# Attention with scores and values issued two slots at a time, and five places for the exponentials

## The chip, the cores and the metric

The kernel runs on one NeuronCore of a Trainium2 chip. It is one program that computes a graph attention network and then a transformer block (self-attention and a mixture of experts) on 1250 nodes. The metric is the device time of one execution in microseconds.

## What is computed

The change touches only the self-attention of the transformer block. Cut to that, the reference is:

```python
# x: [1, 1250, 768], 12 heads of 64
qkv = (x @ Wqkv).reshape(B, T, 3, H, HD)
q, k, v = (qkv[:, :, 0], qkv[:, :, 1], qkv[:, :, 2])
scores = jnp.einsum('bqhd,bkhd->bhqk', q, k) * jnp.float32(HD) ** (-0.5)
attn = jax.nn.softmax(scores, axis=-1)
out = jnp.einsum('bhqk,bkhd->bqhd', attn, v).reshape(B, T, D)
return out @ Wproj
```

Everything is computed in pairs of float16 numbers, a high and a low part, so that the result has nearly the precision of float32.

## The kernel before

Function `attend` takes the 12 heads as six pairs. A pair has 30 **slots** (`SLOTS`): three blocks of 418, 416 and 416 queries times ten tiles of 128 keys (the last has 98). Slot n passes through the engines like this:

- TensorE, `scores(n)`: for each of the two heads two matmuls with 128x128 weights (lines 2204 and 2205) into one of two sets of PSUM banks, chosen by n % 2. It waits until the exponentials of slot n-2 have been taken, since they free the set.
- ScalarE: the exponential of both heads into `work` (line 2039, two instructions), then the high part `p_hi` (line 2048), then whatever job of the plan belongs to slot n.
- VectorE or GpSimd: the low part `p_lo` = `work` - `p_hi` (`split_weights` at line 1903, or line 1982). `pools(n)` says which: GpSimd has three of four slots while the maxima below run, otherwise one of three, and in the last pair every odd one.
- TensorE, `values(n)`: ten matmuls with 128x64 weights, six for the values (line 2218, output in `ACC`) and four for the denominators (line 2223, output in `DEN`). The two heads write the two halves of the partitions.

`work`, `p_hi` and `p_lo` are rings with `RING` places. Once per block of ten slots ScalarE copies the denominators (`copy_den`, at k = 2, between the exponential and the high part) and makes the high part of the output (`finish_hi`, k = 5); VectorE copies the sum (`copy_acc`, k = 2), takes the reciprocal and multiplies (`finish_value`, k = 3, lines 1931 and 1934), and makes the low part of the output (`finish_lo`, k = 7).

Beside pair i the slots carry the **jobs** that prepare pair i + 1, in the order of `plan`: 6 `qk` jobs (18 matmuls each, one in each of slots 0 to 5; ScalarE and then VectorE empty the bank, lines 2006, 2008, 2080, 2082), 60 `max` jobs (one matmul, line 2183, whose maximum per query VectorE takes, line 2094), 5 `v` jobs (36 matmuls of 128 columns, then ScalarE, line 2013, and VectorE, line 2087; in slots 7, 9, 11, 13, 15) and 3 `row` jobs, which need all the maxima (line 2189, emptied at lines 2018 and 2098). Jobs have two PSUM banks in turn, so TensorE may start job j only once VectorE is done with job j-2. VectorE also makes the low part of the projection weights (`split`, line 2064) after the jobs of slots 9, 13 and 19.

Every engine has its own written-out order and never looks past an instruction that waits. In slot n TensorE has: `scores(n+1)`, the first two jobs of slot n, `values(n-2)`, the other jobs of slot n. ScalarE has: exponential of n, high part of n, jobs of n. VectorE has: low part of n (where it is VectorE's) and the steps of k, jobs of n, `split`.

Of the kernel before, what the change touches and what calls it, by code (L numbers as in the profile page):

```python
# [19 lines left out]
F32, F16, BF16, I32, U16 = DT.float32, DT.float16, DT.bfloat16, DT.int32, DT.uint16  # L20
# [4 lines left out]
P = 128  # L25
# [16 lines left out]
PAIRS = ATT_HEADS // 2  # L42
# [5 lines left out]
WIDE = 2 * -(-N // 6)  # L48
# [4 lines left out]
def rows(t):  # L53

    return P if t < NT - 1 else LAST
# [7 lines left out]
def sbuf(nc, scope, name, shape, dtype, side=None):  # L63
    return scope.enter_context(nc.sbuf_tensor(name, shape, dtype, side=side))
# [86 lines left out]
class EdgeCount:  # L151
# [8 lines left out]
    SLOTS = 4  # L160
# [916 lines left out]
class EdgeWeights:  # L1077
# [9 lines left out]
    SLOTS = 6  # L1087
# [425 lines left out]
def aggregate_nodes(nc, s, attention, source02, offsets_b, h_hi, h_lo, x_dram, bias, x1, x1_dram, z2, xt, gain,  # L1513
# [6 lines left out]
    units = [(0, (at, min(256, N - at))) for at in range(0, N, 256)]  # L1520
    RING = z2.shape[1]
    EARLY_TILES = 6
    xt_hi, xt_lo = xt
    with ExitStack() as scope:
# [90 lines left out]
        def _(dve):  # L1615
# [37 lines left out]
            def twice(t):  # L1653
                if t >= RING:

                    dve.wait_ge(turned, 2 * (t - RING) + 2)
                dve.tensor_scalar(z2[:, t % RING, :], x1[:, t, :], moments[:, t, 0:1], factor[:, t, 1:2], ALU.subtract,
                                  ALU.mult).then_inc(normed_twice, 1)
# [78 lines left out]
        def _(pe):  # L1737
            turns = {(7, 0): (0,), (7, 1): (1, 2), (8, 0): (3, 4), (8, 1): (5, 6), (9, 0): (7, 8), (9, 1): (9,)}

            def turn(t):  # L1740
                pe.wait_ge(normed_twice, t + 1)
                for b in range(2):
# [3 lines left out]
                    for c in range(3 * b, 3 * b + 3):  # L1746
                        ins = pe.transpose(s.ps[b][:, (c - 3 * b) * P:(c - 3 * b + 1) * P],
                                           z2[:, t % RING, c * P:(c + 1) * P], s.ident[:, :])
                    ins.then_inc(turned, 1)
# [31 lines left out]
def attend(nc, s, xt, w_qkv, w32, w_loaded, out_hi, out_lo):  # L1781
# [13 lines left out]
    SLOTS = len(BLOCKS) * NT  # L1795
# [3 lines left out]
    todo = [[("qk", m, g)] for m in range(2) for g in range(3)]  # L1799
    QK_JOBS = len(todo)  # L1800
    maxima_jobs = [("max", hd, t, *BLOCKS[g], g) for hd in range(2) for t in range(NT) for g in range(3)]
    MAX_SLOTS = SLOTS - QK_JOBS - 4
    V_TILES = 2
    V_AT = (1, 3, 5, 7, 9)
    for n in range(MAX_SLOTS):
        count = -(-len(maxima_jobs) // (MAX_SLOTS - n))
        todo.append([maxima_jobs.pop(0) for _ in range(count)])
        if n in V_AT:
            todo[-1].insert(0, ("v", 2, V_AT.index(n)))
    todo += [[], [("row", 0)], [("row", 1), ("row", 2)], []]  # L1810
    later = [job for slot_jobs in todo for job in slot_jobs]
    JOBS = len(later)
    plan = [[later.index(job) for job in slot_jobs] for slot_jobs in todo]
# [15 lines left out]
        return max(n for n, job in enumerate(jobs_of[i]) if job[0:2] in kinds or job[0:1] in kinds)  # L1829
    SPLIT_SLOTS = {9: 0, 13: 1, 19: 2}  # L1830
    THIRD_SPLIT = 4
    RING = 4
    with ExitStack() as scope:
        sb = lambda name, shape, dtype: sbuf(nc, scope, f"a_{name}", shape, dtype)
        sem = lambda name: semaphore(nc, scope, f"a_{name}")
# [6 lines left out]
        greatest = sb("greatest", [P, 2, NT], F32)  # L1842

        stack = sb("stack", [P, NT, P], F16)
        work = sb("work", [P, RING, 2, 512], F32)
        p_hi = sb("p_hi", [P, RING, 2, 512], F16)
        p_lo = sb("p_lo", [P, RING, 2, 512], F16)
        inverse = sb("inverse", [P, 512], F32)
        value = sb("value", [P, 2, 512], F32)
        warm = sb("warm", [P, 1], F32)  # L1850
        slots_zeroed = sem("slots_zeroed")
        zeroed = sem("zeroed")
# [28 lines left out]
        def pools(n):  # L1881

            i, r = divmod(n, SLOTS)
            if i == PAIRS - 1:
                return n % 2 == 1
            return r % 4 != 0 if QK_JOBS <= r < QK_JOBS + MAX_SLOTS else r % 3 == 2

        def job_bank(i, n):
            return s.ps[n % LEAD_BANKS] if i == 0 else s.ps[6 + (i * JOBS + n) % 2]
# [254 lines left out]
        def _(pe):  # L2144
            xt_hi, xt_lo = xt

            def job(i, n):
                kind, *what = jobs_of[i][n]
                bank = job_bank(i, n)
                if i >= 1:  # L2150

                    pe.wait_ge(job_dve, i * JOBS + n - 1)
                elif n >= LEAD_BANKS:

                    pe.wait_ge(job_dve, n - LEAD_BANKS + 1)
                if kind == "qk":
                    m, g = what
                    w = WIDTH[g]
                    if g == 0:
                        pe.wait_ge(w_lo_ready, 3 * i + m + 1)  # L2160
                    for k in range(DC):
                        cols = slice(g * 512, g * 512 + w)
                        ins = pair_product(pe, bank[:, 0:w], w_hi[:, m, k, :], w_lo[:, m, k, :], xt_hi[:, k, cols],
                                           xt_lo[:, k, cols], k == 0, k == DC - 1)
                elif kind == "v":
                    g = what[1]
                    if g == 0:
                        pe.wait_ge(w_lo_ready, 3 * i + 3)
                    for t in range(V_TILES * g, V_TILES * (g + 1)):
                        for k in range(DC):  # L2170
                            nodes = slice(t * P, (t + 1) * P)
                            ins = pair_product(pe, bank[:, (t % V_TILES) * P:(t % V_TILES + 1) * P], xt_hi[:, k, nodes],
                                               xt_lo[:, k, nodes], w_hi[:, 2, k, :], w_lo[:, 2, k, :], k == 0,
                                               k == DC - 1)
                elif kind == "max":
                    hd, t, at, w, g = what
                    if i == 0:

                        pe.wait_ge(job_dve, 1 + max(lead.index(("qk", 0, t // 4)), lead.index(("qk", 1, g))))
                    elif n == QK_JOBS:  # L2180

                        pe.wait_ge(job_dve, i * JOBS + QK_JOBS)
                    ins = pe.matmul(bank[0:rows(t), 0:w], q1[:, i % 2, hd, t * P:t * P + rows(t)],  # L2183
                                    k1[:, i % 2, hd, at:at + w], start=True, stop=True)
                else:
                    g, = what
                    pe.wait_ge(maxima_ready, 5 * i + 5)
                    for t in range(4 * g, min(4 * g + 4, NT)):
                        ins = pe.matmul(bank[:, (t % 4) * P:(t % 4 + 1) * P], stack[:, t, :], s.ident16[:, :],
                                        start=True, stop=True)  # L2190
                ins.then_inc(job_product, 1)

            def scores(n):
                i, b, k, at, w, r = slot(n)
                if n % SLOTS == 0:

                    pe.wait_ge(job_dve, (i + 1) * JOBS)
                if n >= 2:

                    pe.wait_ge(exp_ready, n - 1)  # L2200
                for hd in range(2):
                    out = s.ps[2 * (n % 2) + hd][0:r, 0:w]
                    keys = slice(k * P, k * P + r)
                    pe.matmul(out, k1[:, i % 2, hd, keys], q1[:, i % 2, hd, at:at + w], start=True, stop=False)  # L2204
                    ins = pe.matmul(out, k2[:, i % 2, hd, keys], q2[:, i % 2, hd, at:at + w], start=False, stop=True)  # L2205
                ins.then_inc(scores_ready, 1)

            def values(n):
                i, b, k, at, w, r = slot(n)
                wait_lo(pe, n)  # L2210
                if k == 0 and n >= NT:

                    pe.wait_ge(acc_copied, n // NT)
                    pe.wait_ge(den_copied, n // NT)
                for v, p, first, last in ((v_hi, p_hi, True, False), (v_hi, p_lo, False, False), (v_lo, p_hi, False, True)):
                    for hd in range(2):
                        dims = slice(hd * HD, (hd + 1) * HD)
                        pe.matmul(ACC[dims, 0:w], v[0:r, i % 2, k, dims], p[0:r, n % RING, hd, 0:w],
                                  start=(first and k == 0), stop=(last and k == NT - 1))
                for p, first in ((p_hi, True), (p_lo, False)):  # L2220
                    for hd in range(2):
                        dims = slice(hd * HD, (hd + 1) * HD)
                        ins = pe.matmul(DEN[dims, 0:w], s.ones16[0:r, 0:HD], p[0:r, n % RING, hd, 0:w],
                                        start=(first and k == 0), stop=(not first and k == NT - 1))
                ins.then_inc(pv_done, 1)
# [1 line left out]
            for n in range(JOBS):  # L2227
                job(0, n)
            scores(0)
            for n in range(PAIRS * SLOTS):  # L2230
                i = n // SLOTS
                if n + 1 < PAIRS * SLOTS:
                    scores(n + 1)

                todo_now = plan[n % SLOTS] if i + 1 < PAIRS else []
                for j in todo_now[0:2]:
                    job(i + 1, j)
                if n >= 2:
                    values(n - 2)
                for j in todo_now[2:]:  # L2240
                    job(i + 1, j)
            values(PAIRS * SLOTS - 2)
            values(PAIRS * SLOTS - 1)
# [845 lines left out]
```

## Time and profile before

| | us |
|---|---|
| median of three executions | 2090.97 (2089.36 to 2094.51) |
| the profiled execution | 2090.64 |
| its span from first to last instruction | 2088.6 |
| self-attention in it, first `scores` to last `values` | 1130.3 to 1715.5 |

The profile has five compute queues: PE (TensorE), PEld (its weight loads), DVE (VectorE), ACT (ScalarE) and POOL (GpSimd). Names are those of the program, without its buffer numbers. In the names below `bank` is PSUM. A row of the timeline has the start in us, the duration in us, the engine, line and operation, output and input, how many instructions it merges, and in brackets how long the engine was idle before it and what released it. Durations of matmuls overlap each other, so that their cost is read from start to start.

### The profile page before, as it was taken

What the parts mean: (1) busy time and instruction counts of PE and PEld (TensorE: products, weight loads), DVE (VectorE), ACT (ScalarE), POOL (GpSimd) and SP (SyncE); (2) the same over time, 40 slices, a digit from 0 to 9 for tenths busy, and PEclk for the clock granted to TensorE, in tenths of its full rate; (3) what the DMA queues carried; (4) which work ended last, traced back from release to release, by engine and by line L of the source; (5) the groups of instructions that cost most, each with busy time, mean ns of one, the idle gap of its engine ahead of it and who ended that gap; (6) DMA issues with size and microseconds to landing.
All of it is one profiled execution on the core that took longest, in us unless ns stands there. A gap on an engine that the chain in (4) does not pass through costs nothing. (4 is left out here: it accounts for less than half of the span.)

```text
span 2088.6 us, 32087 instructions
## 1 busy us (share of the span) xinstructions
PE 1743.7 (83%) x11746; PEld 985.5 (47%) x11747; DVE 1309.2 (63%) x2373; ACT 1081.0 (52%) x1887; POOL 649.3 (31%) x733
## 2 busy tenths in 40 slices
PE   4889785999998799779638999999999989528995
PEld 2444343555554466545315545454545435315563
DVE  8778777777774322496337667777767756636424
ACT  4675436777783200264403665666666783235432
POOL 7887102433341100042110333333333441230004
PEclk9999996999999799889769999999999998769998
DMA  4011100011111621030160000000000002388537
GB/s 160 1 41 41 25 14 23 17 33 34 34 33 50 195 80 37 1 113 38 69 232 16 24 8 16 8 16 9 9 1 2 1 6 94 140 319 275 200 118 274
DMA packets 88537, 146.66 MB, mean 70 GB/s; under 512 B 14866, under 2 KB 57106, under 8 KB 88384
## 3 DMA queue, kind: packets, MB, share of 16 engines
q1 hardware_dynamic: 82400, 118.21, 17.0%
q0 software_dynamic: 5984, 26.39, 3.8%
q8 instruction: 98, 1.61, 0.3%
q14 instruction: 55, 0.45, 0.1%
HBM read 91.13 MB, written 53.44 MB: 69 GB/s over the span
## 5 line engine op out<-in xcount | busy, mean ns | idle before, releaser
L1982 POOL TENSOR_TENSOR a_p_lo<-a_work,a_p_hi 128x416 f16<-128x416 f32 (+3 forms) x220 | 216.6, 1009 | 442.9 <-ACT a_p_hi L2048 442.9
L2094 DVE TENSOR_REDUCE a_maxima<-bank 128x1 f32<-128x418 f32 (+3 forms) x360 | 195.7, 584 | 27.0 <-PE bank L2183 24.1
L1170 POOL TENSOR_TENSOR x<-g_work,g_p_hi 128x416 f16<-128x416 f32 (+1 forms) x120 | 122.3, 1039 | 278.5 <-ACT g_p_hi L1164 277.8
L2039 ACT ACTIVATE a_work<-bank 128x416 f32<-128x416 f32 (+2 forms) x360 | 165.8, 513 | 50.0 <-PE bank L2205 49.1
L2048 ACT ACTIVATE a_p_hi<-a_work 128x832 f16<-128x832 f32 (+2 forms) x180 | 161.6, 898 | 5.2
L2183 PE MATMUL bank<-a_k,a_q 128*128 128x418 f16 (+3 forms) x360 | 110.5, 353 | 63.4 <-DVE a_k L2082 36.0
L75 PE MATMUL bank<-g_p_hi,h_hi 128*128 128x416 f16 (+1 forms) x480 | 163.4, 340 | 0.0
L76 PE MATMUL bank<-x,h_hi 128*128 128x416 f16 (+1 forms) x480 | 162.9, 339 | 0.0
L77 PE MATMUL bank<-g_p_hi,h_lo 128*128 128x416 f16 (+1 forms) x480 | 162.8, 339 | 0.0
L258 POOL TENSOR_SCALAR h_hi<-e_iota,e_table 125x128 f16<-125x128 f16 x240 | 154.0, 660 | 15.6 <-PE bank L469 15.5
L2204 PE MATMUL bank<-a_q,a_k 128*128 128x416 f16 (+2 forms) x360 | 124.7, 346 | 8.4 <-DVE a_q L2098 8.4
L75 PE MATMUL bank<-p_w_hi,p_x_hi 128*128 128x384 f16 (+1 forms) x320 | 105.6, 330 | 21.9 <-DMA p_x_lo<-hidden_lo 21.9
L2205 PE MATMUL bank<-a_q,a_k 128*128 128x416 f16 (+2 forms) x360 | 123.5, 343 | 0.0
L76 PE MATMUL bank<-p_w_lo,p_x_hi 128*128 128x384 f16 (+1 forms) x320 | 105.5, 330 | 0.0
L77 PE MATMUL bank<-p_w_hi,p_x_lo 128*128 128x384 f16 (+1 forms) x320 | 105.5, 330 | 0.0
L2183 PEld LDWEIGHTS bank<-a_k,a_q 128*128 128x128 f16 (+1 forms) x360 | 35.5, 100 | 139.5 <-DVE a_maxima L2094 71.0
L285 ACT ACTIVATE h_lo<-e_iota,e_table 125x241 f16<-125x241 f16 x240 | 95.8, 488 | 5.5 <-DVE e_table L341 5.5
L1903 DVE TENSOR_TENSOR a_p_lo<-a_work,a_p_hi 128x832 f16<-128x832 f32 (+1 forms) x70 | 72.0, 1028 | 42.0 <-ACT a_p_hi L2048 41.7
L1152 DVE SCALAR_TENSOR_TENSOR g_work<-g_work,CT 128x832 f32<-128x832 f32 (+3 forms) x85 | 89.8, 1057 | 2.0 <-ACT g_work L1146 1.2
L1164 ACT ACTIVATE g_p_hi<-g_work 128x832 f16<-128x832 f32 (+3 forms) x85 | 69.0, 813 | 40.8 <-PE bank L77 29.4
L1476 DVE CUSTOM_DVE_ANT_0 p_product<-bank,p_att 128x384 f32<-128x384 f32 (+1 forms) x40 | 20.7, 555 | 104.5 <-ACT h_hi L1450 104.1
L2803 POOL DMA_INDIRECT arena<-slot_out,slot_of x20 | 22.8, 1138 | 203.5 <-POOLq L2799 197.7
(365 smaller groups left out, 4786.3 us busy)
## 6 DMA issues: line engine op xcount, KB each, us to landing
x_w<-in_L_ffn_W SPq DMA_DIRECT2D x48, 384.0 KB, 4.9
slot_rows<-a_stack SPq DMA_DIRECT2D x2, 5184.0 KB, 23.8
x_row<-slot_rows SPq DMA_DIRECT2D x27, 384.0 KB, 4.4
slot_out<-x_y SPq DMA_DIRECT2D x27, 384.0 KB, 2.6
qkv_w<-in_L_ffn_Wqkv SPq DMA_DIRECT2D x18, 384.0 KB, 3.5
p_w<-in_L_gnn_W SPq DMA_DIRECT2D x4, 1536.0 KB, 6.8
w<-in_L_gnn_W SPq DMA_DIRECT2D x16, 384.0 KB, 6.0
p_x_hi<-hidden_hi POOLq DMA_DIRECT2D x4, 1024.0 KB, 7.8
```

The lines of the kernel that those rows point to most:

```text
L75: pe.matmul(out, lhs_hi, rhs_hi, start=first, stop=False)
L76: pe.matmul(out, lhs_hi, rhs_lo, start=False, stop=False)
L77: return pe.matmul(out, lhs_lo, rhs_hi, start=False, stop=last)
L258: pool.tensor_scalar(self.src_slots(g)[:, j, :], self.iota[0:TILE_E, 0:P], self.table[0:TILE_E, g, 1, j:j + 1], None, ALU.is_equal).then_i ...
L1170: ins = pool.tensor_tensor(self.lo[:, u % 2, k + i, 0:w], work[:, i, :], self.hi[:, u % 2, k + i, 0:w], ALU.subtract)
L1982: ins = pool.tensor_tensor(p_lo[0:r, n % RING, hd, 0:w], work[0:r, n % RING, hd, 0:w], p_hi[0:r, n % RING, hd, 0:w], ALU.subtract)
L2039: ins = act.activation(work[0:r, n % RING, hd, 0:w], s.ps[2 * (n % 2) + hd][0:r, 0:w], ACT.Exp, scale=scale)
L2048: act.activation(p_hi[0:r, n % RING, :, 0:w], work[0:r, n % RING, :, 0:w], ACT.Copy).then_inc(hi_ready, 1)
L2094: ins = dve.tensor_reduce(maxima[0:rows(t), hd * NT + t, g:g + 1], bank[0:rows(t), 0:w], AX.X, ALU.max)
L2183: ins = pe.matmul(bank[0:rows(t), 0:w], q1[:, i % 2, hd, t * P:t * P + rows(t)], k1[:, i % 2, hd, at:at + w], start=True, stop=True)
L2204: pe.matmul(out, k1[:, i % 2, hd, keys], q1[:, i % 2, hd, at:at + w], start=True, stop=False)
L2205: ins = pe.matmul(out, k2[:, i % 2, hd, keys], q2[:, i % 2, hd, at:at + w], start=False, stop=True)
```

## The change

TensorE's loop takes two slots n and n + 1 in one iteration (n even). With `here` the jobs of slot n and `there` those of slot n + 1 its order becomes: first job of `here`, `scores(n+2)`, the rest of `here`, `scores(n+3)`, the first two jobs of `there`, `values(n-2)`, `values(n-1)`, the rest of `there`. The orders of the other engines stay as they are. The rings get five places instead of four, and are WIDE = 418 columns wide in place of 512. The plan ends with two empty slots in place of one, so the 60 `max` jobs lie in 19 slots (6 to 24: four in each of the first three, three in the others) in place of 20 with three each, and the `row` jobs move one slot ahead, to slots 26 and 27.

```diff
-    MAX_SLOTS = SLOTS - QK_JOBS - 4
+    MAX_SLOTS = SLOTS - QK_JOBS - 5
...
-    todo += [[], [("row", 0)], [("row", 1), ("row", 2)], []]
+    todo += [[], [("row", 0)], [("row", 1), ("row", 2)], [], []]
...
-    RING = 4
+    RING = 5
...
-        work = sb("work", [P, RING, 2, 512], F32)
-        p_hi = sb("p_hi", [P, RING, 2, 512], F16)
-        p_lo = sb("p_lo", [P, RING, 2, 512], F16)
-        inverse = sb("inverse", [P, 512], F32)
-        value = sb("value", [P, 2, 512], F32)
+        work = sb("work", [P, RING, 2, WIDE], F32)
+        p_hi = sb("p_hi", [P, RING, 2, WIDE], F16)
+        p_lo = sb("p_lo", [P, RING, 2, WIDE], F16)
+        inverse = sb("inverse", [P, WIDE], F32)
+        value = sb("value", [P, 2, WIDE], F32)
...
             scores(0)
-            for n in range(PAIRS * SLOTS):
+            scores(1)
+            for n in range(0, PAIRS * SLOTS, 2):
                 i = n // SLOTS
-                if n + 1 < PAIRS * SLOTS:
-                    scores(n + 1)
-
-                todo_now = plan[n % SLOTS] if i + 1 < PAIRS else []
-                for j in todo_now[0:2]:
+                here, there = (plan[n % SLOTS], plan[n % SLOTS + 1]) if i + 1 < PAIRS else ([], [])
+                for j in here[0:1]:
+                    job(i + 1, j)
+                if n + 2 < PAIRS * SLOTS:
+                    scores(n + 2)
+                for j in here[1:]:
+                    job(i + 1, j)
+                if n + 3 < PAIRS * SLOTS:
+                    scores(n + 3)
+                for j in there[0:2]:
                     job(i + 1, j)
                 if n >= 2:
+
                     values(n - 2)
-                for j in todo_now[2:]:
+                    values(n - 1)
+                for j in there[2:]:
                     job(i + 1, j)
             values(PAIRS * SLOTS - 2)
             values(PAIRS * SLOTS - 1)
```

## Rows read from the trace of the kernel before

**Rows 1.** Busy time of each engine over the span, from the page.
```profile
PE 1743.7 (83%) x11746; PEld 985.5 (47%) x11747; DVE 1309.2 (63%) x2373; ACT 1081.0 (52%) x1887; POOL 649.3 (31%) x733
```
**Rows 2.** Windows of pairs two, four, five and six: stretch, length, busy us by engine, granted clock, DMA.
```profile
1235.20:1342.10 106.90, 99.29 (x778) 52.12 (x778) 75.83 (x123) 67.91 (x120) 37.85 (x38) 0.98 0.04 12
...
1447.60:1553.00 105.40, 97.70 (x778) 51.67 (x779) 75.62 (x123) 67.92 (x120) 37.86 (x38) 1.00 0.02 5
1553.00:1656.60 103.60, 97.60 (x778) 51.68 (x778) 72.52 (x120) 65.98 (x117) 36.87 (x38) 1.00 0.01 1
1656.60:1715.50 58.90, 57.36 (x450) 25.41 (x450) 28.55 (x27) 54.67 (x97) 30.59 (x32) 1.00 0.00 1
```
**Rows 3.** Windows of the fourth pair: jobs of slots 0-5, 6-15, 16-25, 26-29.
```profile
1449.38:1480.02 30.64, 30.44 (x194) 15.44 (x193) 17.35 (x28) 17.17 (x32) 4.34 (x5) 1.00 0.00 1
1480.02:1517.81 37.79, 35.30 (x353) 21.28 (x352) 27.45 (x46) 22.89 (x42) 16.96 (x17) 1.00 0.04 12
1517.81:1545.41 27.60, 23.94 (x172) 11.08 (x171) 24.61 (x39) 19.70 (x34) 13.64 (x14) 1.00 0.00 1
1545.41:1554.82 9.41, 8.06 (x68) 3.90 (x66) 6.22 (x12) 8.20 (x15) 2.92 (x4) 1.00 0.01 2
```
**Rows 4.** Timeline of PE at the end of the last pair.
```profile
1705.61 0.35 PE L2204 MATMUL bank<-a_q,a_k 128*128 128x416 f16 x1
...
1706.41 0.37 PE L2218 MATMUL bank<-a_p_hi,a_v_hi 128*64 128x416 f16 x2
...
1707.41 0.35 PE L2204 MATMUL bank<-a_q,a_k 128*128 128x416 f16 x1
...
1710.06 0.37 PE L2218 MATMUL bank<-a_p_hi,a_v_hi 128*64 128x416 f16 x2
...
1710.96 0.36 PE L2218 MATMUL bank<-a_p_hi,a_v_hi 128*64 128x416 f16 x2
```
**Rows 5.** Timeline of PE and DVE in slots 19 and 20 of the fourth pair.
```profile
1527.30 0.35 PE L2183 MATMUL bank<-a_k,a_q 128*128 128x416 f16 x1
...
1527.69 0.59 DVE L2094 TENSOR_REDUCE a_maxima<-bank 128x1 f32<-128x416 f32 x1 [0.37 <-PE bank L2183]
...
1528.19 0.52 PE L2183 MATMUL bank<-a_k,a_q 128*128 128x418 f16 x2
1528.19 0.95 DVE L2064 SCALAR_TENSOR_TENSOR a_w_lo<-qkv_w,a_w_hi 128x768 f16<-128x768 f32 x1
...
1528.64 0.37 PE L2218 MATMUL bank<-a_p_hi,a_v_hi 128*64 128x416 f16 x2
...
1529.06 1.02 DVE L1903 TENSOR_TENSOR a_p_lo<-a_work,a_p_hi 128x832 f16<-128x832 f32 x1
...
1529.99 1.08 DVE L2094 TENSOR_REDUCE a_maxima<-bank 128x1 f32<-128x418 f32 x2
```
**Rows 6.** Timeline of DVE around the reciprocal of slot 23, and the matmul behind it.
```profile
1536.45 2.74 DVE L1931 RECIPROCAL a_inverse<-a_inverse 128x416 f32<-128x416 f32 x1
1539.23 0.59 DVE L1934 TENSOR_TENSOR a_value<-a_value,a_inverse 128x416 f32<-128x416 f32 x1
1539.74 1.62 DVE L2094 TENSOR_REDUCE a_maxima<-bank 128x1 f32<-128x418 f32 x3
...
1540.38 0.35 PE L2183 MATMUL bank<-a_k,a_q 128*128 128x416 f16 x1 [2.42 <-DVE a_maxima L2094]
```
**Rows 7.** Timeline of PE and ACT around the first `qk` job of the fourth pair.
```profile
1453.77 0.38 PE L77 MATMUL bank<-fxt_hi,a_w_lo 128*128 128x512 f16 x1
...
1454.19 0.59 ACT L2006 ACTIVATE a_q<-bank 64x512 f16<-64x512 f32 x1 [3.84 <-PE bank L77]
...
1455.40 0.93 ACT L2039 ACTIVATE a_work<-bank 128x418 f32<-128x418 f32 x2
```
**Rows 8.** Timeline of PE: first matmul of a `v` job, and the matmul behind it.
```profile
1483.74 0.22 PE L75 MATMUL bank<-a_w_hi,fxt_hi 128*128 128x128 f16 x1
...
1485.75 0.34 PE L2183 MATMUL bank<-a_k,a_q 128*128 128x418 f16 x1
```

## The prediction

> **What bounds the kernel now.** The page comes first: TensorE is busy for 83% of the span and VectorE for 63% [rows 1]. That is a mean over stages, and the change touches only self-attention, so the windows by pair come next. A pair that carries the next one's jobs takes 103.6 to 106.9 us, with TensorE busy for 97.6 to 99.3 and a granted clock of 0.98 to 1.00 [rows 2]. The last pair carries no jobs and takes 58.9, with TensorE busy for 57.4 and ScalarE for 54.7: two engines are full there [rows 2]. The fourth pair cut by kind of job then shows where TensorE isn't alone. With `qk` jobs it is full (30.44 of 30.64). In the last maxima VectorE has the higher load (24.61 of 27.60 against 23.94) [rows 3]. So three engines are near their limit, each somewhere.
>
> **What is saved.** I read TensorE from start to start. Slots of the last pair repeat every 1.80 us, with 0.80 from scores to values and 1.00 from values to scores; values directly behind values take 0.90 [rows 4]. Four score matmuls cost 0.70 (0.89 from a `max` matmul over one scores to the next `max`, less 0.18 for the first) [rows 5]. So a change from 128x128 weights to 128x64 and back costs about 0.21 per round trip. One round trip per two slots saves 15 x 0.21 = 3.15 us in a pair, wherever TensorE sets the pace. The Trainium skill ("TensorEngine Tiling (Array Packing)", Key Properties) says that a switch of tiling mode drains the array, and this trace agrees with its 0.21; by that rule alone the change would be a gain, which is the first rival.
>
> **What is added: ScalarE in front of the second scores.** `scores(n+3)` needs the exponential of n+1, and ScalarE takes that only after it has emptied the job of n. Before, that job was followed by values, another scores and another job. Now the job of slot n (`here`) stands directly ahead of the two scores. For a 512-column `qk` job, counted from its last matmul: the copies start after 0.42, the exponential after 1.63 and ends at 2.56 [rows 7], TensorE goes on at some 2.63. On its own it would be there at 0.22 + 0.70 = 0.92. Wait 1.70, at n = 0 and 4. The 256-column job at n = 2 has shorter copies (estimate 0.8 for both, from 1.21 at 512): about 1.3. The `row` job at n = 26 has one copy fewer, so 1.1. At n = 28 the two `row` jobs of slot 27 stand between ScalarE's exponentials of 27 and 28: I add 1.1 there. The Trainium skill ("TensorE: Matmul & The Clock Gate", part 1) calls the queues of ScalarE and VectorE strictly first in, first out, which speaks against the change: without that order the waits of this part would be nil, with it they are as summed here.
>
> So slots 0 to 5: before 30.64 [rows 3], minus 0.63 and a small old wait of 0.25, plus 1.7 + 1.3 + 1.7, gives 34.4.
>
> **What is added: VectorE idle during two values.** There are two job banks. VectorE starts 0.39 (0.37 when idle) after a `max` matmul; maxima follow each other at 0.52 (three in 1.62); TensorE may start the next matmul on a bank 0.64 after that bank's maximum started (1539.74 to 1540.38) [rows 5, 6]. Call the matmuls M, the scores S, the values V. M costs 0.18, S 0.71, M to V 0.26, V V then M 1.91.
>
> Slots 18 and 19, nothing else on VectorE: M1 0, S 0.18, M2 0.89, M3 would be at 1.07 but M1's maximum starts only at 0.71, behind that of the M before it, so 1.35; S 1.53, M4 2.24, M5 2.42, V V 2.68, M6 4.59, next M1 4.77. Without a wait it would be 4.49. Before, a slot took 1.80 + 3 x 0.18 = 2.34, two 4.68. So more than the round trip saved is used up by the 0.28 of wait. And during V V VectorE has at most two maxima, 1.03 of work in 2.0 us.
>
> The idle time is not where VectorE has other work. All its work of an even slot (low part 0.93, `copy_acc` 0.5 as an estimate from a maximum of the same width, and `split` 0.87 after odd slots [rows 5]) lies between M6 and M1, and delays M3 one for one. Before, a slot hid about 0.7 of such work (2.34 less three maxima, 1.62). Work of an odd slot, between M3 and M4, is hidden up to 1.3. With M3's wait taken as 0.28 + W (or W where a `v` job went before, or a little less):
> slots 16 (0.93): 5.39; 18: 4.77; 20 (0.87 + 0.93 = 1.80): 6.57; 22 (0.5, and the reciprocal with its product, 3.29 [rows 6], in slot 23, of which 1.94 shows): 7.21; 24 (0.93, three maxima): 4.86. Sum 28.8 for slots 16 to 25, where 27.60 were [rows 3]. The long wait of 2.42 shrinks, the short ones grow.
>
> Slots with a `v` job (2.01 us [rows 8]) in `there`: S and V V and six M come to 6.49. After V V now stand three M in a row (M5, M6, next M1) on two banks, so M1 starts 1.01 after M5 in place of 0.35: 0.66 of wait. Slots 10 and 14, each behind a `split`: 6.49 + 0.66 + 0.84 = 7.99; slot 12 (0.5 + 0.93): 8.55, and its reciprocal in slot 13 hides behind the `v` job; slot 8 with seven M: 8.57; slot 6 with eight M, four in a row: 8.50, and 0.3 for the last `qk` job. Sum 41.9 for slots 6 to 15, where 37.79 were [rows 3] (three more maxima lie there, 0.5 of the difference).
>
> Slots 26 to 29: three columns of work, 4.25 + 1.1 and 3.41 + 1.1, 9.9 against 9.41 [rows 3].
>
> **Costed at nothing.** The ring of five: no wait for a ring place shows, and the two-slot order needs about one place more. The narrower rings: same element counts per instruction; a changed stride could cost or save a few ns in each of 180 ScalarE and low-part instructions, at most 1 us either way. The first iterations: same instructions. What lies behind attention shifts as a whole.
>
> **The last pair.** ScalarE is busy for 54.67 of 58.90 [rows 2] and has no wait to give. The 3.15 of TensorE buys nothing; ScalarE starts it behind the `row` jobs and gets a longer way back: +1.2.
>
> **Sum.** A pair: 34.4 + 41.9 + 28.8 + 9.9 = 115.0 against 105.4, +9.5. Four of them +38. The fifth has no `split` (3 x 0.87 less): 112.4 against 103.6, +8.8. With +1.2: +48. The profiled execution took 2090.64, 0.3 below the median of 2090.97, so 2139.
>
> **Rivals.**
> *Only the drains.* If scores and jobs were early enough everywhere, five pairs would keep 3.15 each and the last nothing: -15.8, 2075. For it: TensorE is the fullest engine of all [rows 2]. Against it: the order on ScalarE. It decides from the point where the new waits of a pair stay under 3.15 us; I count over 12.
> *ScalarE's waits without VectorE's.* Maxima as before less the drains: a pair -3.15 + 4.7 + 1.1 - 0.2 = +2.4, in all +13, 2104. It needs VectorE to hide 0.93 between M6 and M1.
> *VectorE's without ScalarE's.* 9.5 less 4.7 and 1.1 is +3.7 a pair, +20 with the last pair, 2111. It needs the exponential of n+1 to be taken before the job of n is emptied, which the code doesn't do.
> *The clock falls as well.* The second pair took 1.5 longer than the fourth at the same work, with a granted clock of 0.98 against 1.00 [rows 2]. With waits in each iteration there are more chances: one or two such losses a pair add 7 to 15; I take 12, 2151.
> *The drain isn't saved* (the gap belongs to each first value matmul): +16, 2155. Rows 4 speak against it: values behind values show no gap.
>
> **How the numbers follow.** Forecast 0.56, clock 0.11, drain not saved 0.03, VectorE alone 0.08, ScalarE alone 0.09, and a mixture of small hidings that ends above 2097 counts with these two. Only the drains 0.10, and 0.03 that gain and loss cancel. The range 2103 to 2156 holds all but the rival on the other side and the tie. 0.3% is 6.3 us, about what a measurement here can tell from no change. Faster 0.10, same 0.03, slower 0.87.
>
> **What would show it.** In the fourth pair: waits of TensorE for ScalarE's exponential at line 2204, three of 1.3 to 1.7 and one of 1.1; waits at line 2183 for VectorE's maxima in nearly each iteration, 0.3 to 2.1; VectorE idle for about 1 us behind each V V; values behind values at 0.90; and windows of 34, 42, 29 and 10. Wrong it would be if the waits for exponentials are missing, or if the pair with its jobs takes less than 105.

## The result: slower by 3%, and by more than forecast

The changed kernel takes 2156.0 us (median of four executions, 2150.8 to 2157.6), the kernel before 2092.7 beside it. The ratio is 1.030, with a 95% interval of 1.028 to 1.033. The profiled execution took 2157.57 with a span of 2155.7, so 66.9 more than the one before. The forecast was 2139, that is +48, in a range of 2103 to 2156.

The page answers to [rows 1]. TensorE works as long as before, in more time:
```profile
PE 1742.6 (81%) x11746; PEld 991.4 (46%) x11747; DVE 1314.7 (61%) x2378; ACT 1076.6 (50%) x1887; POOL 647.4 (30%) x723
```
The windows of pairs two, four, five and six, cut at the second scores of a pair. ([rows 2] are cut at the first scores: a full pair comes out the same, but the last pair is 1.8 shorter by this cut, 57.1 in place of 58.9.)
```profile
1247.45:1366.93 119.48, 99.10 (x779) 53.25 (x779) 77.06 (x125) 67.07 (x120) 38.09 (x36) 0.97 0.04 11
...
1486.39:1605.86 119.47, 99.09 (x778) 53.26 (x779) 77.09 (x125) 67.08 (x120) 38.09 (x36) 0.97 0.02 4
1605.86:1718.56 112.70, 95.74 (x778) 52.31 (x778) 73.18 (x122) 64.89 (x117) 36.75 (x36) 1.00 0.00 1
1718.56:1780.50 61.94, 55.71 (x456) 27.15 (x456) 28.83 (x28) 54.74 (x97) 30.64 (x32) 1.00 0.00 1
```
Pair four is 14.0 longer, pair five 9.1 (8.8 were forecast). The granted clock is 0.97 against 1.00 in pair four. The work is the same, so TensorE's busy time should have shrunk by the saved round trips, as it did in pair five (97.6 to 95.7), and yet it rose from 97.7 to 99.1. The fourth pair by kind of job, from the first job matmul of one iteration to that of another, answers to [rows 3]:
```profile
1489.09:1523.95 34.86, 30.27 (x194) 15.56 (x193) 18.39 (x31) 17.56 (x32) 4.00 (x5) 1.00 0.00 0
1523.95:1566.35 42.40, 35.02 (x354) 21.62 (x354) 28.03 (x46) 22.59 (x43) 17.73 (x16) 1.00 0.04 11
1566.35:1599.06 32.71, 26.01 (x167) 11.99 (x168) 26.46 (x42) 18.41 (x31) 14.61 (x14) 0.90 0.00 1
1599.06:1608.56 9.50, 7.80 (x68) 4.09 (x67) 4.20 (x7) 8.52 (x15) 1.75 (x2) 1.00 0.01 2
```
The forecasts were 34.4, 41.9, 28.8 and 9.9. Three of the four hold within 0.5; slots 16 to 25 miss by 3.9, and there the clock is at 0.90.

**The waits for ScalarE** stand where they were expected. Timeline of PE and ACT at the first `qk` job of pair four (it answers to [rows 7]):
```profile
1492.77 0.38 PE L77 MATMUL bank<-fxt_hi,a_w_lo 128*128 128x512 f16 x1
1492.98 0.34 PE L2204 MATMUL bank<-a_q,a_k 128*128 128x418 f16 x1
...
1493.18 0.59 ACT L2006 ACTIVATE a_q<-bank 64x512 f16<-64x512 f32 x1 [4.17 <-PE bank L77]
...
1493.79 0.59 ACT L2008 ACTIVATE a_q<-bank 64x512 f16<-64x512 f32 x1
1494.40 0.93 ACT L2039 ACTIVATE a_work<-bank 128x418 f32<-128x418 f32 x2
...
1495.39 0.35 PE L2204 MATMUL bank<-a_q,a_k 128*128 128x418 f16 x1 [1.53 <-ACT a_work L2039]
```
The second scores start 2.62 after the job's last matmul (2.63 forecast). The other waits are 1.10, 1.53 and, behind the `row` jobs, 0.93 and 0.48.

**The maxima.** Timeline of PE, DVE and POOL in slots 20 to 22, which answers to [rows 5]:
```profile
1569.61 0.37 PE L2218 MATMUL bank<-a_p_hi,a_v_hi 128*64 128x416 f16 x2
...
1570.52 0.34 PE L2218 MATMUL bank<-a_p_hi,a_v_hi 128*64 128x416 f16 x2
...
1571.88 2.15 DVE L2094 TENSOR_REDUCE a_maxima<-bank 128x1 f32<-128x416 f32 x4 [0.95 <-PE bank L2183]
...
1576.51 2.62 POOL L1982 TENSOR_TENSOR a_p_lo<-a_work,a_p_hi 128x416 f16<-128x416 f32 x2 [2.85 <-ACT a_p_hi L2048]
...
1576.64 0.59 DVE L2094 TENSOR_REDUCE a_maxima<-bank 128x1 f32<-128x416 f32 x1 [1.25 <-PE bank L2183]
1577.15 1.15 DVE L2064 SCALAR_TENSOR_TENSOR a_w_lo<-qkv_w,a_w_hi 128x768 f16<-128x768 f32 x1
...
1578.22 1.79 DVE L1903 TENSOR_TENSOR a_p_lo<-a_work,a_p_hi 128x832 f16<-128x832 f32 x1
...
1579.94 1.71 DVE L2094 TENSOR_REDUCE a_maxima<-bank 128x1 f32<-128x418 f32 x3
...
1580.57 0.45 PE L2183 MATMUL bank<-a_k,a_q 128*128 128x416 f16 x1 [2.92 <-DVE a_maxima L2094]
1580.82 0.55 PE L2204 MATMUL bank<-a_q,a_k 128*128 128x416 f16 x1
```
Values stand 0.91 behind values, VectorE idles 0.95 and 1.25 behind them, and its other work then stands in front of M3: all as forecast. Two things are new. VectorE's two subtractions take 1.15 and 1.79 where [rows 5] have 0.95 and 1.02, and GpSimd's takes 2.62 at the same time. And behind the wait a score matmul takes 0.55. Windows of pair four show the clock:
```profile
1576.60:1580.50 3.90, 1.06 (x7) 0.39 (x4) 3.86 (x5) 0.93 (x2) 2.53 (x2) 1.00 0.00 0
1580.50:1584.00 3.50, 3.43 (x13) 1.42 (x15) 2.20 (x5) 0.00 (x0) 0.00 (x0) 0.53 0.02 5
...
1590.60:1594.30 3.70, 1.83 (x11) 0.65 (x7) 3.67 (x7) 2.28 (x5) 0.10 (x1) 1.00 0.00 0
...
1594.70:1598.00 3.30, 3.25 (x15) 1.42 (x17) 2.95 (x8) 1.02 (x2) 1.91 (x2) 0.54 0.00 0
```
In the first TensorE was busy for 1.06 of 3.90, and in the third for 1.83 of 3.70; the windows behind them, the second and the fourth, have a granted clock of 0.53 and 0.54, that is nearly all at half the full clock, its lower level of 1.2 GHz. In the third window there is no wait as long as the one in front of M3:
```profile
1592.29 0.87 PE L2183 MATMUL bank<-a_k,a_q 128*128 128x416 f16 x2 [1.47 <-DVE a_maxima L2094]
```
It is the wait for the reciprocal of slot 23. So the clock falls twice in pair four, behind a wait of 2.92 and behind one of 1.47.

**The last pair** took 61.0 from its second scores to its last values where 56.0 were (+1.2 forecast). Timeline of PE and ACT at its slot k = 2:
```profile
1724.75 0.35 PE L2204 MATMUL bank<-a_q,a_k 128*128 128x418 f16 x1
...
1724.86 0.52 ACT L1912 ACTIVATE a_inverse<-bank 128x416 f32<-128x416 f32 x1 [1.11 <-PE bank L2223]
...
1725.27 0.89 ACT L2048 ACTIVATE a_p_hi<-a_work 128x836 f16<-128x836 f32 x1
1726.06 0.92 ACT L2039 ACTIVATE a_work<-bank 128x418 f32<-128x418 f32 x2
...
1727.04 0.35 PE L2204 MATMUL bank<-a_q,a_k 128*128 128x418 f16 x1 [1.40 <-ACT a_work L2039]
```
ScalarE has taken the exponential of a k = 2 slot and now waits 1.11 for `copy_den`, which needs the values of slot k = 9 before it. TensorE issues those only behind the scores of k = 2 and k = 3, so they end at the start of the next iteration. The exponential of k = 3 is queued behind the late copy, and the second scores of that next iteration (k = 5, the last line) wait 1.40 for it. It happens three times.

### The profile page after: what moved, and what is told of

It reads as the page before. It is cut to its first block and busy times, and to the rows that moved or that the text cites. A ratio compares the mean times of both kernels' runs of the same rounds, so it can differ in the third digit from the quotient of the medians.

```text
span 2155.7 us, 32080 instructions
## 1 busy us (share of the span) xinstructions
PE 1742.6 (81%) x11746; PEld 991.4 (46%) x11747; DVE 1314.7 (61%) x2378; ACT 1076.6 (50%) x1887; POOL 647.4 (30%) x723
## 5 line engine op out<-in xcount | busy, mean ns | idle before, releaser
L2204 PE MATMUL bank<-a_q,a_k 128*128 128x416 f16 (+2 forms) x360 | 126.9, 352 | 37.4 <-ACT a_work L2039 34.0
L2205 PE MATMUL bank<-a_q,a_k 128*128 128x416 f16 (+2 forms) x360 | 126.0, 350 | 0.0
L1903 DVE TENSOR_TENSOR a_p_lo<-a_work,a_p_hi 128x832 f16<-128x832 f32 (+1 forms) x75 | 80.7, 1076 | 44.9 <-ACT a_p_hi L2048 44.5
```

## The experiments

Effects are differences of medians, against 2156.0 for the changed kernel; ratios are to the kernel before. An interval S(a) to S(b) runs from the first score matmul of slot a to that of slot b, in pair four if nothing else is said. It is read off the timeline.

**1. The price of a round trip.** The kernel before, with each slot's scores and values in two halves, so that a slot has two round trips between 128x128 and 128x64 weights:
```diff
-                    scores(n + 1)
+                    scores(n + 1, (0,))
+                if n >= 2:
+                    values(n - 2, denominators=False)
+                if more:
+                    scores(n + 1, (1,))
...
-                    values(n - 2)
+                    values(n - 2, sums=False)
```


> The kernel before with two round trips between 128x128 and 128x64 weights per slot in place of one: scores of head 0, the six value matmuls, scores of head 1, the first jobs, the four denominator matmuls, the other jobs. Theory (a round trip costs 0.21): in the last pair a slot goes from 1.81 to about 2.02, the pair +6 us; in slots with qk jobs +0.21 each; in all 180 x 0.21 = 38 less what the waits for VectorE hide, 25 to 38: 2116 to 2129. Rival (the gap belongs to something else at the first values matmul): under 0.05 a slot, 2091 to 2100.

Measured: 2162.1, ratio 1.034 (1.031 to 1.036), so more than expected. Scores of its last pair on the timeline of PE:
```profile
1739.26 0.35 PE L2204 MATMUL bank<-a_q,a_k 128*128 128x416 f16 x1
...
1740.37 0.35 PE L2204 MATMUL bank<-a_q,a_k 128*128 128x416 f16 x1
...
1741.30 0.35 PE L2204 MATMUL bank<-a_q,a_k 128*128 128x416 f16 x1
```
A slot takes 2.04 in place of 1.81, so a round trip costs 0.23; slots with a `qk` job go from 5.70 to 5.93. The forecast's 0.21 holds. The rule of the Trainium skill ("TensorEngine Tiling (Array Packing)", Key Properties) that a switch drains the array agrees with it; that the 0.23 is a drain and not another cost of the switch, no run here shows. 180 x 0.23 = 41 explains little more than half of the 73 by which this run is above the kernel before. The rest is waits that the halves bring (TensorE for VectorE's copy of the sum 3.04 in one of the `qk` slots, for ScalarE's copy of the denominators 0.59 in the last pair) and stretches at the lower clock. So this run prices the round trip, by its slots, and not the whole.

**2. The other parts of the change alone.** First the kernel before with the new plan only (`MAX_SLOTS` less one, a second empty slot at the end):

> The kernel before with the changed plan alone: 60 max jobs in slots 6 to 24, row jobs in slots 26 and 27, one slot at a time, ring of four. Theory (the plan isn't what costs; three more maxima stand in slots with a v job, the wait of 1.35 for the row jobs goes away, VectorE has as much to do): -1 to +1 us a pair, 2085 to 2096. Rival (the denser maxima cost a share of what the change costs): 2 us a pair or more, 2101 and above.

Measured: 2087.9, ratio 0.999 (0.998 to 1.001). S(98) to S(100) grows from 7.15 to 8.19 with its extra maxima, S(114) to S(120) shrinks from 17.26 to 15.26: the plan costs nothing; the 1.5 us that it may give is within the noise. Then the kernel before with the ring of five and the narrower rings, and the two-slot order in the last pair only:
```diff
-    RING = 4
+    RING = 5
...
-            for n in range(PAIRS * SLOTS):
+            for n in range((PAIRS - 1) * SLOTS):
...
+            scores((PAIRS - 1) * SLOTS + 1)
+            for n in range((PAIRS - 1) * SLOTS, PAIRS * SLOTS, 2):
+                for m in (n + 2, n + 3):
+                    if m < PAIRS * SLOTS:
+                        scores(m)
+                values(n - 2)
+                values(n - 1)
```


> The kernel before with a ring of five, and with the two-slot order in the last pair alone. Theory (that pair loses by the copy of the denominators, about 1.4 us in each of three blocks, and gains nothing from fewer round trips since ScalarE is full): last pair from 56.0 (start of its second scores to the start of the last values) to about 60, in all +4: 2094. Rival (TensorE sets that pair, ten fewer round trips at 0.21 and more): -3, 2087. Pairs one to five as before: the ring alone does nothing (under 1 us in pair four).

Measured: 2094.6, ratio 1.002 (1.000 to 1.003); last pair 59.4 against 56.0, and pair four 105.45, unchanged under the ring of five. Neither the plan nor the rings cost anything under the old order, so the 60 us by which the five pairs grew need TensorE's new order in them, alone or together with the fifth place (run 5).

**3. ScalarE's order.** The changed kernel, with ScalarE taking the exponential of n + 1 before the jobs of slot n (n even):
```diff
+                if n % 2 == 0:
+                    exponential(n)
...
                 act.activation(p_hi[0:r, n % RING, :, 0:w], ...
+                if n % 2 == 0:
+                    exponential(n + 1)
                 if i + 1 < PAIRS:
                     for j in plan[n % SLOTS]:
```


> The kernel after, but ScalarE takes the exponential of slot n+1 (n even) before it empties the jobs of slot n. Theory (the jobs of n stand between TensorE and its second scores): the waits at line 2204 for ScalarE in a pair (1.7, 1.3, 1.7, 1.1 and about 0.6) go, 5 to 6.4 us a pair, so 25 to 32 us less than after: about 2127. Rival (TensorE has that wait anyway, for the high and low parts or for the bank): under 8 us less, and the waits show up in front of line 2218 or 75.

Measured: 2126.5, ratio 1.017 (1.016 to 1.019), 29.5 less. Timeline of PE and ACT at the same job (its lines lie seven later):
```profile
1471.39 0.38 PE L77 MATMUL bank<-fxt_hi,a_w_lo 128*128 128x512 f16 x1
...
1471.61 0.34 PE L2211 MATMUL bank<-a_q,a_k 128*128 128x418 f16 x1
...
1472.32 0.34 PE L2211 MATMUL bank<-a_q,a_k 128*128 128x418 f16 x1
...
1473.03 0.90 ACT L2053 ACTIVATE a_p_hi<-a_work 128x836 f16<-128x836 f32 x1
```
The second scores follow after 0.71 with no wait. So the order of ScalarE's queue is this part of the loss. The Trainium skill ("TensorE: Matmul & The Clock Gate", part 1) calls that queue strictly first in, first out, and the 1.53 that comes and goes with the order agrees. S(98) to S(108) stays at 42.39: the maxima have their own loss.

**4. VectorE's work in front of M3.** The changed kernel with the third split at slot 17 instead of 19, so that it no longer meets the low part of slot 20:
```diff
-    SPLIT_SLOTS = {9: 0, 13: 1, 19: 2}
+    SPLIT_SLOTS = {9: 0, 13: 1, 17: 2}
```


> The kernel after, but the third low part of the projection weights comes after slot 17 in place of 19, so that it isn't followed directly by the low part of slot 20. Theory (one wait of 2.92 us, made of 1.15 and 1.79 on VectorE while GpSimd subtracts too, and after it the clock stands at 1.2 GHz for slots 22 and 23 and again for slots 25, 26): same work, but two waits of about 1.2 to 1.5, clock 1.00 throughout; 2.5 to 4.5 us in each of pairs two to four: 8 to 14 us less, about 2145. Rival (the clock fell for another reason): the clock of pairs two to four stays at 0.97, under 4 us less.

Measured: 2145.9, ratio 1.026 (1.024 to 1.028). M3 on its timeline of PE:
```profile
1566.04 0.35 PE L2183 MATMUL bank<-a_k,a_q 128*128 128x416 f16 x1 [1.21 <-DVE a_maxima L2094]
...
1571.94 0.35 PE L2183 MATMUL bank<-a_k,a_q 128*128 128x416 f16 x1 [1.28 <-DVE a_maxima L2094]
```
Two waits of 1.2 to 1.3 take the place of one of 2.92, and no lower clock follows either of them, in any pair. The clock falls only once in the five pairs, in the iteration of slot 24 of pair two, behind the 1.47 for the reciprocal (S(26) to S(28) of the pair takes 6.49 there, 5.26 or 5.27 in the others), where the changed kernel has seven falls. The same work costs less when it doesn't stand in one place. Next, which slots leave their low part to VectorE:
```diff
-            return r % 4 != 0 if QK_JOBS <= r < QK_JOBS + MAX_SLOTS else r % 3 == 2
+            return r % 4 != 1 if QK_JOBS <= r < QK_JOBS + MAX_SLOTS else r % 3 == 2
```


> The kernel after, but in slots 6 to 24 VectorE has the low part of slots 9, 13, 17, 21 in place of 8, 12, 16, 20, 24, so that it lies between the maxima M3 and M4 of an iteration and not between M6 and M1. Theory (idle time of VectorE lies in the two values, work at the seam of even slots is exposed, work of odd slots is hidden): 0.9 us less in each of five iterations, and 0.8 more in slot 20 where it now meets GpSimd's subtraction, and the clock falls of 3 us a pair may go with the 2.92 wait; 5 to 8 us a pair, 25 to 38 us in all: about 2125. Rival (VectorE's sum of work sets the pace wherever it lies): less than 5 us.

Measured: 2137.2, ratio 1.023 (1.020 to 1.026), 19 less where 25 to 38 were expected. S(130) to S(132) of pair five falls from 8.57 to 8.01 and S(142) to S(144) from 5.90 to 4.76, so the place in front of M3 costs; but S(108) to S(110) grows from 5.33 to 5.63 and S(144) to S(146) from 7.20 to 7.56. A likely reason, not tested, is that odd slots hide less than the 1.3 that I counted once the reciprocal or the output's low part is there as well.

**5. The fifth place.** The changed kernel with `RING = 4`:

> The changed kernel with a ring of four places for the exponentials in place of five. Theory (the second score of an iteration needs the place whose values were done an iteration earlier, so the fifth place is never what is waited for): no change against the changed kernel, 2154 to 2158. Rival (the fifth place lets ScalarE write ahead): slower than the changed kernel by 0.3 us for each of some 90 iterations, 2170 or more.

Measured: 2147.8, ratio 1.026 (1.025 to 1.028): 8 us faster than with five places, which neither theory had. Every interval of the five pairs is the same to 0.02 but those of the iterations of slots 20 and 24 (and one of 5.26 for 5.21 behind a fall of the clock). Timeline of PE, DVE and POOL in slots 20 to 22 of pair four:
```profile
1566.16 0.95 DVE L2064 SCALAR_TENSOR_TENSOR a_w_lo<-qkv_w,a_w_hi 128x768 f16<-128x768 f32 x1
...
1567.02 1.02 DVE L1903 TENSOR_TENSOR a_p_lo<-a_work,a_p_hi 128x832 f16<-128x832 f32 x1
...
1567.26 2.54 POOL L1982 TENSOR_TENSOR a_p_lo<-a_work,a_p_hi 128x416 f16<-128x416 f32 x2 [2.72 <-ACT a_p_hi L2048]
...
1568.60 0.35 PE L2183 MATMUL bank<-a_k,a_q 128*128 128x416 f16 x1 [1.94 <-DVE a_maxima L2094]
1568.79 0.34 PE L2204 MATMUL bank<-a_q,a_k 128*128 128x416 f16 x1
```
Four places hold ScalarE back: its high part waits 0.58 (at 1564.55) for the values that free its place. So it comes later, and GpSimd starts 1.1 behind VectorE's first subtraction and not 0.64 ahead of it. VectorE's two take 0.95 and 1.02 again, and M3 waits 1.94. Together the two profiles hold all four combinations of the interval S(22) to S(24) of a pair:

| | VectorE slowed | VectorE not slowed |
|---|---|---|
| lower clock behind it | 9.17 (five places, pair four) | 8.19 (four places, pair two) |
| full clock | 7.54 (five places, pair one) | 6.57 (four places, pair four) |

The slowing costs 0.97 and the clock 1.6, and without both the interval takes 6.57, the forecast to the hundredth. The rows of the mixed cases, pair one with five places, and pair two with four:
```profile
1220.36 1.16 DVE L2064 SCALAR_TENSOR_TENSOR a_w_lo<-qkv_w,a_w_hi 128x768 f16<-128x768 f32 x1
1221.44 1.79 DVE L1903 TENSOR_TENSOR a_p_lo<-a_work,a_p_hi 128x832 f16<-128x832 f32 x1
...
1223.97 0.34 PE L2204 MATMUL bank<-a_q,a_k 128*128 128x416 f16 x1
```
```profile
1333.09 1.02 DVE L1903 TENSOR_TENSOR a_p_lo<-a_work,a_p_hi 128x832 f16<-128x832 f32 x1
...
1334.67 0.50 PE L2183 MATMUL bank<-a_k,a_q 128*128 128x416 f16 x1 [1.94 <-DVE a_maxima L2094]
1334.96 0.55 PE L2204 MATMUL bank<-a_q,a_k 128*128 128x416 f16 x1
```
The iteration of slot 24 has the same slowing. In pair five, where the clock doesn't fall, S(26) to S(28) takes 5.27 with five places and 4.89 with four (4.86 were forecast). VectorE's four small instructions for the `row` jobs, beside GpSimd's subtraction with five places and ahead of it with four:
```profile
1709.84 0.82 DVE L2107 TENSOR_SCALAR a_stack<-a_greatest 128x10 f16<-128x10 f32 x2
...
1710.70 0.93 DVE L2111 SCALAR_TENSOR_TENSOR a_stack<-a_greatest,a_stack 128x10 f16<-128x10 f32 x2
```
```profile
1697.46 0.27 DVE L2107 TENSOR_SCALAR a_stack<-a_greatest 128x10 f16<-128x10 f32 x2
...
1697.76 0.29 DVE L2111 SCALAR_TENSOR_TENSOR a_stack<-a_greatest,a_stack 128x10 f16<-128x10 f32 x2
```
By the profiles, the five pairs are 9.2 shorter with four places: 4.1 by the slowing around slot 20, 3.3 by two falls of the clock fewer there, and 1.9 in the iteration of slot 24, where slowing and clock mix. Only the slowing is explained by the place; which pairs the clock falls in changes from one execution to another (run 6), so its share may be chance.

In the last pair the rival's mechanism holds: an iteration takes 3.75 with four places and 3.48 with five, since ScalarE's high part waits for the values that free its place.

**6. The copy in the last pair.** The changed kernel with the denominators copied one slot later:
```diff
-                if k == 2 and n > NT:
+                if k == 3 and n > NT:
                     copy_den(act, n // NT - 1)
```


> The kernel after, but ScalarE copies the denominators at k = 3 in place of k = 2. Theory (in the last pair the copy at k = 2 waits 1.4 us for the values of slot n-3, which the two-slot order issues later, and ScalarE is full there): the three waits of 1.40 before line 2204 at k = 5 go, the last pair 61 to about 57 us, 4 us less in all: 2152. Rival (ScalarE's queue had that slack, TensorE sets the end): the last pair stays at 61. The other pairs: no change either way.

Measured: 2154.3, ratio 1.030 (1.028 to 1.033). The median alone would tell nothing of 2 us; the profile does: the last pair takes 57.4 in place of 61.0, and the waits of 1.40 are gone. The kernel before has 56.0, so 1.4 is left where the forecast had 1.2. In pairs one to five the wait of 2.92 stands as in the changed kernel, but the clock falls behind it in pair one and not in pair two.

**7. Three remedies together** (3, 4 with slot 17, and 6), and the same with four places:

> The kernel after with three repairs: ScalarE takes the exponential of n+1 before the jobs of n, copies the denominators at k = 3, and the third split comes after slot 17. Theory (three causes that add): 29 + 4 + 10 less than after, 2113; a pair 109.5 to 110. What is left above before is the maxima's part: slots 6 to 25 take about 70 us where 65.4 were. Rival (the repairs overlap): 2120 and above.

> The kernel with the three remedies together (exponential of the second slot first, denominators copied at k = 3, third split at slot 17), with a ring of four places in place of five. Theory (in the paired order the fifth place only lets ScalarE and GpSimd run ahead, where it does no good): no more than 3 us either way from the three remedies with five places, 2111 to 2118. Rival (with the exponential of n + 1 taken early, ScalarE needs the place whose values still stand in TensorE's order, so the wait moves in front of the jobs): 1 us or more in each pair's qk iterations and in the last pair, 2122 or more.

Measured: 2114.4, ratio 1.012 (1.010 to 1.015), and 2117.0, ratio 1.012 (1.010 to 1.015). The parts add up (29.5, 10.1 and about 3 against 41.6). The fifth place, which cost 8 us in run 5, costs nothing here: the kernel with four is 2.6 slower, nearly all of it in the last pair (59.8 against 57.3). What stays, +25, lies mainly at the maxima. In pair four S(98) to S(108) takes 42.40 against 37.42 (38.46 with the new plan alone, which puts three more maxima there) and S(108) to S(120) 34.85 against 32.55 (1.1 of that is a fall of the clock), while S(90) to S(98) gains 1.2. No run takes this part away, so that it comes from VectorE's idle time behind the values is read from the timeline and not shown by a run.

**8. Two slots at a time only where no maxima are made.** The plan and the ring are those of the changed kernel, ScalarE takes the exponential of n + 1 early in these slots as in run 3, and the other slots and the last pair have the old order:
```diff
+        def double(n):
+            return n // SLOTS < PAIRS - 1 and (n % SLOTS < QK_JOBS or n % SLOTS >= SLOTS - 4)
```


> The two-slot order only where no maxima are made: slots 0 to 5 and 26 to 29 of pairs one to five, with ScalarE taking the second slot's exponential ahead of the first slot's jobs; the old order, one slot at a time, in slots 6 to 25 and in the whole last pair. Theory (the loss comes from the maxima seams and from ScalarE's order, and what is left of the pairing is a small gain there): slots 0 to 5 about 1 us shorter than before in each pair, slots 26 to 29 1 to 1.7 us shorter, so some 13 us less in five pairs, about 2077. Rival (the paired order costs by itself wherever it stands, through the wait of the second values for the first group's copies): no gain, 2088 to 2100.

Measured: 2092.0, ratio 1.000 (0.999 to 1.001), so the theory falls and the rival's side holds, for another reason. S(90) to S(96) takes 28.11 where the new plan alone has 28.67, but S(96) to S(98), where the old order takes over, takes 7.67 against 6.97. That 0.70 is no loss by itself, since one `values` (0.9) has moved from ahead of S(96) to behind it. At slot 26 the order changes back, and S(116) to S(118) takes 2.74 against 3.83. S(118) to S(120) then takes 4.98 against 4.12, with a wait of 0.53 for VectorE to empty the last `row` job. All four together are 0.1 shorter, where five saved round trips would be 1.1. Also, the wait of 2.42 behind the reciprocal stands as in [rows 6], and in pairs two to five the clock falls behind it (a score matmul at 0.55 in pair four); it fell in pairs one and two of the kernel before and in pairs one to three with the new plan alone. In pair four that is 1.4.

## Why the prediction was right in direction and wrong in size

**Right, by the runs.** The round trip (0.21 forecast, 0.23 in run 1). ScalarE's waits (1.7, 1.3, 1.7, 1.1 and 1.1 forecast; 1.53, 1.10, 1.53, 0.93 and 0.48 measured; undone by run 3). VectorE's idle time behind the values and its other work in front of M3: the iterations of slots 6, 8, 12, 18 and 22 were forecast as 8.50, 8.57, 8.55, 4.77 and 7.21, and took 8.51, 8.57, 8.54, 4.76 and 7.20. Pair five, with no split and no fall of the clock, came to 112.7 for 112.4. That it is so close is partly luck: it has 0.6 of slowing that the sum lacked, and smaller terms of the other sign, the `row` slots above all, make up for most of it.

**Wrong: three terms that the sum lacked.** It came to 66.9 for 48, 18.9 too much or, in the median, 2156 for 2139.

- *The clock* (the rival "the clock falls as well", which I left out of the likeliest case and gave 0.11). Behind the wait of M3 in the iteration of slot 20 it fell in pairs two to four, 1.6 each, and in that of slot 24 in pairs one to four, 1.0 each (6.30 against 5.27 in pair five): 9.0, less the 2.5 that the kernel before loses in its pairs one and two, so 6.5. The rival's size, one or two falls a pair, was right; its mistake was to be a chance beside the forecast. I had costed a step of 6.57 with a TensorE that stands still for 1.9 of it at full clock throughout. That a long wait causes the fall is shown only in part: with waits of 1.2 and 1.3 the first fall stayed away in all pairs of run 4, and with 1.94 it came in one of four in run 5. It isn't a rule: pair one had the wait of 2.92 without it, and the second fall stands behind waits of 1.47.
- *VectorE and GpSimd slow each other* (the prices 0.93 and 0.87 of the part on VectorE). I took both from rows in which GpSimd stood still. In the paired order both engines get their subtractions at the same time. It costs 0.97 in the iteration of slot 20 in four pairs (run 5) and 0.2 in pair five, 0.4 in that of slot 24 in each pair, and 0.4 behind each split of slots 9 and 13 in four pairs, whose instruction of line 2064 takes 1.37 there: 9.1. For the splits that rests on their durations; no run has moved GpSimd away from them. The kernel before has one such row in each of four pairs, 1.76 for 0.95 behind slot 13, and I hadn't looked for it.
- *The copy in the last pair* (the term "+1.2"). I said that ScalarE has no wait to give and didn't follow `copy_den` to what it waits for, although it is queued ahead of an exponential that the second scores need. Three waits, 3.6 to 3.8 us (run 6).

These make some 19.3. The rest are small terms of both signs: slots 26 to 29 at 9.5 for 9.9, slots 0 to 5 at 34.9 for 34.4, and 2.0 behind the last values, where nothing was changed (375.1 for 373.1).

**Two edits that I costed at nothing.** The new plan: right within 2 us. The ring of five: wrong under the new order. It gives 0.27 per iteration in the last pair, and costs 8 us net. In the profiles the slowing of VectorE, since GpSimd starts just when VectorE works, costs some 6 in the five pairs and more falls of the clock 3, and the last pair gives 2.4 back. Under the old order it does nothing (pair four of run 2), and neither does it cost with the three remedies (run 7).

**Open.** Why the clock falls behind some of these waits and not behind others of the same length in the same execution. How much of the loss at the maxima is VectorE's idle time behind the values. And whether a third bank for the jobs would take away what is left at the maxima: it wasn't tried.

## What to carry to other kernels

Issuing like with like saves a small, certain sum per switch (0.23 us here), and leaves whoever is fed by the other kind idle meanwhile; ask first which engine that is and whether it has work of its own that could stand there. Price an instruction under what will run beside it after the change, not from a row where its neighbour was idle. When a sum opens waits of 1.5 to 3 us on TensorE in each round, put some stretches at the lower clock into the forecast itself: in these profiles the clock fell behind 10 of 12 waits of 2.92, 12 of 20 of 2.42 and one of four of 1.94, and behind 1.47 in four of five pairs of the changed kernel. And follow every copy in a queue to what it waits for.

## What the runs showed of the hardware

A subtraction of VectorE with both inputs in SBUF and one of GpSimd do not run side by side at full speed in these traces. GpSimd's two take 1.91 with no subtraction of VectorE beside them (the window from 1594.70 above) and 2.62 beside one; VectorE's takes 1.02 alone or when it starts first (1567.02) and 1.79 when GpSimd started first. VectorE's instructions on ten columns suffer most: pairs of them take 0.82 and 0.93 in place of 0.27 and 0.29 (run 5). VectorE's ends at 1580.01, 0.88 behind GpSimd's (1579.13), so nearly all of its work comes after the other's, as if they took turns. The Trainium skill ("SBUF — State Buffer", SBUF: two separate sides) says so: whichever of the two starts first has the shared port pair for the whole instruction, and the other blocks. These rows agree.

A larger buffer can make a kernel slower with no wait of its own: five places took 8 us more than four in run 5, in the greater part through the time at which GpSimd starts, and 2.6 us less in run 7, where ScalarE's order and the place of the third split had changed.

The clock doesn't fall in the same places each time, though the wait ahead of them is the same: behind the wait of 2.92 in the iteration of slot 20 it fell in pairs two, three and four of the changed kernel, and in pairs one, three and four of the kernel of run 6.
